# Graph network on one core: building the adjacency in 25 stretches of 60 chunks instead of 15 of 100

## What was changed

The window shrinks from 25 turns to 15 (from 100 chunks to 60), so that there are 25 windows in place of 15. Each of the first 20 has four tiles of features (behind turns 0, 4, 8, 12) where each of the first 13 had six. ScalarE copies a tile two turns behind the additions that it follows, where it was three; with 15 turns a copy three behind turn 12 would fall outside the window.

```diff
-WTURNS = 25
+WTURNS = 15
 WCH = WTURNS * GRP
 WINS = 2
 NWIN = TURNS // WTURNS
-EARLY, STEP = 21, 6
+EARLY, STEP = 21, 4
 HIGH = 33600
-AHEAD = 3
+AHEAD = 2
```

## What the kernel has to compute

```python
def _L0_gnn_ref(X, ..., edge_index, msg_steps):      # GCN, D = 128
    ...
    for _ in range(msg_steps):                        # 3
        h = x @ W_conv
        msg = h[row] * norm[:, None]
        agg = jax.ops.segment_sum(msg, col, num_segments=n) + b_conv
        x = _layer_norm(x + agg, ln_g, ln_b)
    ...
x = x + _L0_gnn_ref(h, ..., edge_index, 3)
x = x + _L1_gnn_ref(h, edge_attr_16, ..., src, dst)  # needs a row of features for each edge
x = x + _L2_gnn_ref(h, ..., edge_type_8)
x = x + _L3_gnn_ref(h, src, dst, edge_weight)
```

## Baseline

| what | value |
|---|---|
| median of three runs | 6409.02 us |
| profiled execution, its time / its span | 6412.65 us / 6410.8 us |
| VectorE / TensorE / ScalarE / GpSimd busy | 5285.2 / 4126.3 / 1867.0 / 2996.1 us |
| windows: first L1570 at / last additions done | 350.03 / 1442.76 us |
| L1570 of the windows with index 13 and 14 | 1316.57 / 1383.00 us |
| starts of L1563 in window 14, turns without features | 1386.96, 1389.14, 1391.33 us |
| last scatter of GpSimd | before 1304 us |
| granted TensorE clock, 400 to 1300 us | 0.50 |

### Its profile

One profiled execution on the slowest core, in us unless ns is written; L12 is line 12 of the kernel. 1 busy time (PEld: TensorE's weight loads), 2 busy tenths in 40 slices (PEclk: granted clock), 3 DMA queues, 4 the chain that ended last, 5 costly groups with the idle time before them and its releaser, 6 DMA issues.

```text
span 6410.8 us, 79948 instructions
## 1 busy us (share of the span) xinstructions
PE 4126.3 (64%) x24589; PEld 2740.4 (43%) x24589; DVE 5285.2 (82%) x7719; ACT 1867.0 (29%) x3874; POOL 2996.1 (47%) x2522
## 2 busy tenths in 40 slices
PE   3633333336687888888888655488888888555554
PEld 1422222223344333333333222178777787444443
DVE  8577777774325999999999899899977998699999
ACT  1167777771101333333333222111111111111111
POOL 3777777700004555555555465367756776000000
PEclk6555555558886888888888777789988998555555
DMA  1111111110001111111111111122212222233331
GB/s 38 37 39 28 29 28 28 28 63 2 0 3 26 46 46 46 46 47 48 47 47 46 33 27 26 51 83 87 83 58 74 84 85 81 83 107 116 107 115 68
DMA packets 192200, 342.44 MB, mean 53 GB/s; under 512 B 71443, under 2 KB 116134, under 8 KB 191295
## 3 DMA queue, kind: packets, MB, share of 16 engines
q1 hardware_dynamic: 130095, 315.83, 14.6%
q0 software_dynamic: 61712, 21.50, 2.5%
HBM read 267.74 MB, written 75.91 MB: 54 GB/s over the span
## 4 chain that ended last, share of the span: by engine, by line
DVE 39%; PE 25%; POOL 15%; issue 15%; ACT 3%; DMA 1%; DVEq 0%; SPq 0%; POOLq 0%; ACTq 0%
POOL sorted_d L634 12%; PE ps L1042 7%; DVE arena L1712 5%; PE ps L845 5%; PE ps L905 4%; DVE arena L1855 3%; PE ps L991 3%; DVE arena L1850 2%; DVE arena L1924 2%; DVE arena L1918 2%; DVE arena L1734 2%; DVE arena L1723 2%; POOL arena L689 2%; DVE arena L1584 2%; PE ps L1015 2%
## 5 line engine op out<-in xcount | busy, mean ns | idle before, releaser
L644 POOL DMA_INDIRECT arena<-h_tab,arena x808 | 885.5, 1096 | 1371.1 <-DMA h_tab<-nodes 686.6
L634 POOL DMA_INDIRECT sorted_d<-arena x808 | 859.5, 1064 | 302.2 <-issue 256.8
L905 PE MATMUL ps<-arena,ident 128*128 128x512 f32 x1616 | 913.4, 715 | 107.9 <-DVE arena L1741 107.9
L1042 PE MATMUL ps<-arena 128*128 128x128 f32 x6000 | 815.5, 295 | 46.2 <-DVE arena L1879 41.0
L1042 PEld LDWEIGHTS ps<-arena 128*128 128x128 f32 x6000 | 759.1, 206 | 61.3 <-issue 56.0
L1015 PE MATMUL ps<-arena 128*128 x6000 | 549.3, 205 | 292.4 <-issue 277.9
L1584 DVE TENSOR_TENSOR arena<-arena,ps 128x128 f32 x1500 | 429.1, 286 | 246.4 <-PE ps L816 81.1
L1015 PEld LDWEIGHTS ps<-arena 128*128 128x128 bf16 x6000 | 431.8, 105 | 424.7 <-issue 334.0
L687 POOL TENSOR_TENSOR arena<-arena 128x160 f32<-128x160 f32 x300 | 428.4, 1428 | 394.7 <-ACT arena L1293 393.9
L1712 DVE TENSOR_TENSOR arena<-ps,arena 128x1024 f32<-128x1024 f32 (+1 forms) x504 | 574.3, 1187 | 31.9 <-PE ps L886 16.8
L1879 DVE TENSOR_TENSOR arena<-arena 128x1280 f32<-128x1280 bf16 x300 | 511.9, 1706 | 83.1 <-POOL arena L689 83.1
(11 more groups left out here) (379 smaller groups left out, 7088.4 us busy)
## 6 DMA issues: line engine op xcount, KB each, us to landing
arena<-rows_d SPq DMA_DIRECT2D x300, 640.0 KB, 3.9
comb_d<-arena SPq DMA_DIRECT2D x101, 384.0 KB, 2.8
feat_d<-nodes SPq DMA_DIRECT2D x101, 200.0 KB
arena<-feat_d SPq DMA_DIRECT2D x101, 200.0 KB
arena<-h_tab,arena POOLq DMA_INDIRECT x983, 2.7
sorted_d<-arena POOLq DMA_INDIRECT x808
arena<-fresh_d SPq DMA_DIRECT2D x101, 64.0 KB, 2.8
ef_d<-in_edge_attr_dram SPq DMA_DIRECT2D x1, 6445.0 KB
```

Source lines behind the costliest of these rows:

```text
L634: g.indirect_dma_start(sorted_d, bass.IndirectOffsetOnAxis(idx[:, c:c + 1], axis=0), rec[:, s, t, :], None).then_inc(S(f"scattered{t % 2}" ...
L644: g.indirect_dma_start(hsrc[:, t % 3, s, :], None, h_tab[0], bass.IndirectOffsetOnAxis(from_i[:, c:c + 1], axis=0)).then_inc(S(f"hsrc_in{t ...
L905: mm = pe.matmul(ps[:, 4, :], ident[:, :], terms[:, t % 2, slot, :], start=slot == 0, stop=slot == SLOTS - 1)
L1042: mm = pe.matmul(acc[:, bass.ds(to[c // GRP], P)], ohe[:, (n - 1) % 2, c, :], spread[:, (n - 1) % 2, c, :], start=False, stop=False, skip_ ...
```

## Forecast, written ahead of the run

VectorE was taken to bound the stretch of the windows. Late boundaries, 20 x 6.15 us (3.8 load wait + 2.35 product wait) in place of 13 x 2.5, add 91 us: 6499 us, range 6472 to 6525.

## Measured

The edit cost 1.2% of the run time.

The kernel takes 6488.61 us (median of four runs, 6486.0 to 6490.45) against 6411.9 us before (four runs, 6407.07 to 6415.44): 76.7 us slower, a ratio of 1.012 with a 95% interval of 1.0102 to 1.0137. The span of the profiled execution grew from 6410.8 to 6488.6 us.

The account below looks back on a forecast made before the run.

Parts of the forecast that it names:

- VectorE bounds this stretch: In the windows: VectorE sets the time, 2.18 us per turn without features; turns, feature tiles and register reads keep their number.
- GpSimd's scatter of the records holds nothing up: Beside the windows: GpSimd's scatter ends before the last windows and delays nothing.
- VectorE waits 3.8 us for the load at each of 20 boundaries: At starts of windows after four-tile windows: data 7.7 us behind the last tile, 3.9 us of turns left, 3.8 us wait.
- wait for the first product: At each late boundary, after the load: 1.9 to 2.8 us with 15 registers, counted as 2.35; mean 2.5 us before.
- The lower bound: Least wait for the product: first addition 3.8 us after the data's arrival, 1.9 filled by types and source rows, 1.9 left.
- The last four boundaries are loaded early: At the last four window boundaries: loads are issued early, and each boundary costs under 1 us.
- The copy of the features two turns behind in place of three: ScalarE's copy of feature tiles in the windows: costs nothing more, as it waits for TensorE's turning anyway.
- The sum, +91 us: Over all windows: 20 late boundaries at 6.15 us replace 13 at 2.5 us, 123 - 32 = +91 us.
- The other side: At window boundaries: load stays hidden, 25 boundaries at about 1 us save some 10 us, giving 6399 us; chance of faster 0.03.

## Afterwards

### Why the prediction was right

The main cause of the slower time is that each window's load goes out too late: it is issued when the last tile of features of the window before is stored, and the smaller window leaves two turns behind that tile in place of four. VectorE waited 67.1 us for loads where it had waited 0.9 us, and issuing the load earlier, with all 25 windows kept, took the kernel from 6488.6 to 6383.2 us.

- *VectorE bounds this stretch, and turns, tiles and registers stay the same in number.* Right. It was busy 5283.2 us, 5285.2 us before; the stretch of the windows grew by 74.3 us of the 77.8 us that the span grew.
- *GpSimd's scatter of the records holds nothing up.* Right, though the chain of waits on the page puts 13% of the span on it (12% before). Its last scatter comes at about 1300 us in both kernels, and the same windows with an earlier load ended 105 us earlier beside a scatter that ended at 1308 us.
- *Behind the last tile of features two turns, 3.9 us, are left, and VectorE waits 3.8 us for the load at each of 20 boundaries, 76 us.* The mechanism was right and the number of boundaries exact. The wait was 3.36 us (67.1 / 20): the data came 7.2 us behind the tile in the mean, where 7.7 us was read from the larger window, mostly because it landed sooner after its issue (2.4 us in place of 2.8). This is the term of the sum that was sized too large, by 9 us.
- *Then 1.9 to 2.8 us of wait for the first product, 2.35 us in the mean, in place of 2.5.* Right: it alternated between 1.90 and 2.56 us, 2.23 us in the mean, at the 20 boundaries that were loaded late. The lower bound had been taken over unchanged from the larger window without a reason, and that it held was luck. At every other boundary the product waits for ScalarE's rows and not for the registers: it starts 2.44 us behind the turning of the records with 25 registers and with 15.
- *The last four boundaries are loaded early and cost under 1 us each.* Right: 0.20 us each.
- *The copy of the features two turns behind in place of three costs nothing, as it waits for TensorE's turning anyway.* Right: alone in the kernel before it gave 6411.5 us against 6411.4 us. ScalarE's copies waited 168.7 us in all for the turning before, and 199.4 us with that edit.
- *The sum, +91 us, and with it 6499 us.* Measured were 6488.6 us. With the measured waits it is 20 x (3.36 + 2.23) - 13 x 2.5 = 112 - 32 = +79 us; the windows grew by 74.3 us and the kernel by 76.7 us. The 5 us between are waits inside the windows, 3.1 us less in all, and VectorE's work, 1.7 us less; the sum had neither.
- *The other side: if the smaller load stayed hidden, fewer registers at each boundary would save some 10 us.* The load did not stay hidden, as its way shrank by only 0.5 us. The saving itself is real: with the load issued early in both, 25 windows were 8.7 us faster than 15.

That it is the lateness and not the number of windows was shown from both sides. With 15 windows and the load as late as after the change the kernel took 6464.5 us, 53 us more than before, with 3.5 us of wait for the load at each of 13 boundaries. With the load early, 15 windows took 6391.9 us and 25 windows 6383.2 us. The number of boundaries then says how often the lateness is paid: 13 late ones cost 53 us, 20 cost 77 us. So the smaller window is in itself a small gain, 8.7 us; it was lost many times over in the place of one instruction in a queue. Most of the gain lies at the windows' starts: with the load early, VectorE's waits for the first product of a window add up to 15.8 us with 25 registers to read and to 8.6 us with 15.

The Trainium skill, on its page "DMA: Bandwidth & Descriptors", section "Rules for kernel authors", advises to issue a transfer early and to wait for it late, so that its fixed cost overlaps with computing. The runs agree: with 25 windows the two buffers hid the load only with its issue moved forward, which was worth 105 us. With 15 windows the load was hidden already, and the earlier issue was still worth 20 us, as the turning of the records and the reading of the registers then began before VectorE needed them.

### What to carry to other kernels

Two buffers hide a transfer only if its issue is early too. When a stage is cut into smaller pieces, look in the queue for what stands ahead of the next load, and count how much work is left behind that point: the work shrinks with the piece, the way of the load hardly does (7.7 us with 25 turns, 7.2 us with 15). Put loads ahead of stores that wait for the end of the computing, and before giving up on a smaller piece, try it with its load moved.

### What the runs showed of the hardware

Reading registers from a table in on-chip memory takes TensorE long enough to show. In the windows with an odd index the first product came 5.42 us behind the turning of the records with 25 registers to read and 3.10 us with 15, 0.22 and 0.21 us for each register. In the windows with an even index it came 2.44 us behind, with 25 registers and with 15, and 0.1 us behind ScalarE's rows. Even counted from the start of the turning, 3.10 us, the 25 registers took there at most 0.12 us each, about half. The Trainium skill, on its page "Runtime: NRT & Kernel Launch", section "Instruction fetch mechanics", gives about 200 ns for each register that the runtime's own instructions load around a kernel. Of the kernel's own reads here, the slower ones come near that figure and the faster ones do not.

Not expected, and left open, is why the two kinds of window differ. VectorE's wait for the first product alternated with them, 3.85 and 1.15 us at two boundaries of the kernel before, 2.56 and 1.90 us after. The waits followed the parity of the window's index at all 13 boundaries behind tiles of features before the change and at all 20 after it. No run here tells why.
